# Reordering the setup of a graph network kernel: target numbers first, degree count and first table ahead of masks and positions

### What does this kernel compute?

```python
src, dst = with_self_loops(edge_index)          # 200,000 edges + one loop per node
deg  = segment_sum(ones_like(dst), dst)         # degree of each target
dinv = rsqrt(deg)
h    = x @ W
msg  = h[src] * (dinv[src] * dinv[dst])[:, None]
out  = segment_sum(msg, dst) + b
# layer 1: an edge network, added at source and target; layer 2: two such convolutions
# layer 3: three rounds of segment_sum(x[src] * edge_weight, dst), each with two matmuls and a batch norm
x = layernorm(x + layer(x))                     # after each of the four layers
```

### What does the change do?

Target numbers and the row before each partition's first (`before_c`) are loaded first, on a semaphore of their own, and the order test waits for these two only. After the degree one-hots VectorE takes the degree count, then splits the source numbers, then makes the scale and the table of phase 0; the source indices come behind the table, and masks, `summed` and node positions behind those. The wait for all loads stands ahead of the split of the source numbers. No operation is added or removed except waits.

```diff
--- before.py
+++ after.py
@@ -217,7 +217,7 @@
             W[name] = (sb("w_" + name, shape), ap, kind)
 
 
-        inputs_in = sem("inputs_in")
+        early_in, inputs_in = sem("early_in"), sem("inputs_in")
         zero_in = sem("zero_in")
         zero_made = sem("zero_made")
         consts = sem("consts")
@@ -302,8 +302,9 @@
 
         HT_EXTRA = {k: NC * max(0, k - 6) for k in TURNED}
 
-        LOADS = [(x_cur[:], x_nodes), (dst_i, dst_cols), (src_i, src_cols), (edge_w, weight_cols), (before_c, before),
-                 (first_b, first_row.partition_broadcast(P))]
+
+        EARLY = [(dst_i, dst_cols), (before_c, before)]
+        LOADS = [(x_cur[:], x_nodes), (src_i, src_cols), (edge_w, weight_cols), (first_b, first_row.partition_broadcast(P))]
         for name, (t, ap, kind) in W.items():
             LOADS.append((t[:], ap.partition_broadcast(P) if kind == "row" else ap))
 
@@ -314,6 +315,8 @@
 
         @block.sync
         def _(sp):
+            for dst, source in EARLY:
+                sp.dma_start(dst, source).then_inc(early_in, 16)
             for dst, source in LOADS:
                 sp.dma_start(dst, source).then_inc(inputs_in, 16)
             for name, source in (("src_cols", src_cols), ("src_row", src_row), ("time_cols", time_cols)):
@@ -424,6 +427,7 @@
                 sp.wait_ge(result_ready, c + 1)
                 sp.dma_start(out[:, at], x_cur[:, at]).then_inc(result_out, 16)
             sp.wait_ge(result_out, 16 * NC)
+            sp.wait_ge(early_in, 16 * len(EARLY))
             sp.wait_ge(inputs_in, 16 * len(LOADS))
             sp.wait_ge(copies_in, 48)
             sp.wait_ge(zero_in, 32)
@@ -977,6 +981,7 @@
                     ts(digit_hot, iota_f, digit_col, None, ALU.is_equal).then_inc(digit_ready, 1)
 
                 v.wait_ge(cols_in, 16)
+                v.wait_ge(inputs_in, 16 * len(LOADS))
                 for q, source in enumerate((src_i, dst_i, edge_w, time_i)):
                     then(nc.vector.tensor_copy(edges[:, :, q], source))
                 for d in range(2):
@@ -1033,7 +1038,7 @@
             step.up(ts(tri[:], iota_f[:], part_f[:], None, ALU.is_ge))
             step.up(ts(low[:], iota_f[:], part_f[:], None, ALU.is_lt))
             step.up(ts(upper[:], iota_f[:], part_f[:], None, ALU.is_gt))
-            v.wait_ge(inputs_in, 16 * len(LOADS))
+            v.wait_ge(early_in, 16 * len(EARLY))
 
 
             step.up(tt(col_f[:, 1:T], dst_i[:, 1:T], dst_i[:, 0:T - 1], ALU.is_lt))
@@ -1071,12 +1076,38 @@
                     hot(hot_lo[:, h], dst_lo, bass.ds((i * 2 + h) * U, U), P)
                     hot(hot_hi[:, h], dst_hi, bass.ds((i * 2 + h) * U, U), J).then_inc(hot_ready, 1)
 
+            v.wait_ge(counted, 1)
+            step.up(ts(small[:, 0], ps_out[:, 0, 0:J], 1.0, None, ALU.add))
+            step.up(nc.vector.tensor_copy(deg_dst[:], ps_out[:, 0, 0:J]))
+            settle()
+            v.sem_inc(deg_ready, 1)
+            v.sem_inc(root_ready, 1)
+            v.wait_ge(inputs_in, 16 * len(LOADS))
             parts(src_i, src_lo, src_hi)
+            v.wait_ge(root_in, 1)
+            settle()
+            step.up(nc.vector.reciprocal(small[:, 7], dinv[:]))
+            settle()
+            step.up(nc.vector.tensor_copy(dinv[:], small[:, 7]))
+            settle()
+
+            def make_table(kind, chunk, c):
+
+                if kind == "scaled":
+                    tt(split(own[:, chunk]), split(x_cur[:, chunk]), per_node(dinv, c * C), ALU.mult).then_inc(own_ready, 1)
+                else:
+                    nc.vector.tensor_copy(own[:, chunk], x_cur[:, chunk]).then_inc(own_ready, 1)
+
+            with v.Fori(0, NC) as c:
+                make_table("scaled", bass.ds(c * (C * F), C * F), c)
             step.up(nc.vector.scalar_tensor_tensor(src_idx, src_lo, float(J), src_hi, ALU.mult, ALU.add))
+            settle()
+            for s in range(S):
+                nc.vector.tensor_copy(idx[:, s], src_idx[:, s * U:(s + 1) * U]).then_inc(idx_ready, 1)
+            step.up(nc.vector.tensor_copy(src_idx_pad[:, T:T + S * U], src_idx[:, 0:S * U]))
             step.up(nc.vector.scalar_tensor_tensor(first_idx, dst_lo[:, 0:1], float(J), dst_hi[:, 0:1], ALU.mult, ALU.add))
             step.up(tt(col_f, dst_i, dst_i[:, 0:1].to_broadcast([P, T]), ALU.is_equal))
             settle()
-            step.up(nc.vector.tensor_copy(src_idx_pad[:, T:T + S * U], src_idx[:, 0:S * U]))
             step.up(nc.vector.tensor_reduce(out_of_order[:, 0:1], col_f, AX.X, ALU.add))
             step.up(tt(chain, first_b, dst_i[:, T - 1:T].to_broadcast([P, P]), ALU.is_equal))
             settle()
@@ -1089,16 +1120,9 @@
             step.up(nc.vector.tensor_copy(mask_pad[:, T:T + S * U], mask[:, 0:S * U]))
             for s in range(S):
                 step.up(nc.vector.tensor_copy(mask_g[:, s], mask[:, s * U:(s + 1) * U]))
-                nc.vector.tensor_copy(idx[:, s], src_idx[:, s * U:(s + 1) * U]).then_inc(idx_ready, 1)
             v.sem_inc(summed, S)
 
 
-            v.wait_ge(counted, 1)
-            step.up(ts(small[:, 0], ps_out[:, 0, 0:J], 1.0, None, ALU.add))
-            step.up(nc.vector.tensor_copy(deg_dst[:], ps_out[:, 0, 0:J]))
-            settle()
-            v.sem_inc(deg_ready, 1)
-            v.sem_inc(root_ready, 1)
             v.wait_ge(cum_ready, 1)
             step.up(nc.vector.memset(small[:, 2], 1.0))
             step.up(nc.vector.tensor_copy(small[:, 4], ps_last[:, 1, P:P + J]))
@@ -1119,19 +1143,7 @@
             settle()
             step.up(ts(node_idx[:, 0:J], small[:, 4], float(ZERO_ROW), None, ALU.add))
 
-            v.wait_ge(root_in, 1)
             settle()
-            step.up(nc.vector.reciprocal(small[:, 7], dinv[:]))
-            settle()
-            step.up(nc.vector.tensor_copy(dinv[:], small[:, 7]))
-            settle()
-
-            def make_table(kind, chunk, c):
-
-                if kind == "scaled":
-                    tt(split(own[:, chunk]), split(x_cur[:, chunk]), per_node(dinv, c * C), ALU.mult).then_inc(own_ready, 1)
-                else:
-                    nc.vector.tensor_copy(own[:, chunk], x_cur[:, chunk]).then_inc(own_ready, 1)
 
             CENTER_STEPS = 5
 
@@ -1525,9 +1537,6 @@
                 norm_layer("scaled")
 
             for k in range(PHASES):
-                if k == 0:
-                    with v.Fori(0, NC) as c:
-                        make_table("scaled", bass.ds(c * (C * F), C * F), c)
                 if k == 6:
                     v.sem_inc(o_taken, 2)
                 add_runs(k, weighted=k >= 6)
```

### What does the profiler show before the change?

The page is one execution under the profiler, slowest core; times in us unless marked ns, Lnnn a source line. Parts: engine busy times, 40 slices in busy tenths (PEclk is TensorE's granted clock), DMA queues, the critical chain, the costliest instruction groups (busy, mean ns, idle before and its releaser), DMA issues. The chain is left out here.

```text
span 25218.3 us, 143427 instructions
## 1 busy us (share of the span) xinstructions
PE 2068.0 (8%) x10124; PEld 1662.2 (7%) x10124; DVE 8876.1 (35%) x31525; ACT 930.5 (4%) x1379; POOL 18546.2 (74%) x18343
## 2 busy tenths in 40 slices
PE   2002000000100021111111200010010010001001
PEld 2001000000100021111111200000010010001001
DVE  5332222222222356666666422222233322332333
ACT  0000000000000011111111000000000000000000
POOL 4777777777777778888888477777767767776775
PEclk9999999999999965555555555555555555555555
DMA  3222222222222145455555322222212212221221
GB/s 130 52 52 52 79 79 77 71 78 79 57 52 52 44 115 104 103 102 104 103 102 104 119 52 52 51 51 52 52 48 52 52 46 52 52 52 44 52 52 42
DMA packets 1143023, 1743.23 MB, mean 69 GB/s; under 512 B 390041, under 2 KB 609059, under 8 KB 1142800
## 3 DMA queue, kind: packets, MB, share of 16 engines
q0 software_dynamic: 763520, 710.75, 17.5%
q1 hardware_dynamic: 379456, 1032.02, 11.3%
HBM read 868.05 MB, written 876.33 MB: 69 GB/s over the span
## 5 line engine op out<-in xcount | busy, mean ns | idle before, releaser
L464 POOL DMA_INDIRECT rows<-table,idx x14112 | 13427.5, 951 | 4915.6 <-issue 4915.6
L1179 DVE SCALAR_TENSOR_TENSOR rows<-rows,mask_g 128x64 f32<-128x64 f32 x14112 | 4021.8, 285 | 9324.2 <-DMA rows<-table,idx 7547.1
L513 POOL DMA_INDIRECT by_src<-big,add_idx x1568 | 2525.8, 1611 | 493.7 <-issue 476.4
L499 POOL DMA_INDIRECT rows<-table_s,idx x1568 | 1512.8, 965 | 478.5 <-issue 456.1
L1171 DVE TENSOR_TENSOR rows<-rows,edge_w 128x896 f32<-128x896 f32 x336 | 367.0, 1092 | 3361.2 <-DMA rows<-table,idx 3361.2
L656 PE MATMUL ps_last<-rows,chain 128*128 128x64 f32 x18 | 6.1, 445 | 16042.0 <-DVEq L1192 16042.0
L488 POOL DMA_INDIRECT agg<-partial,nidx x882 | 865.7, 982 | 289.6 <-issue 245.5
L769 PE MATMUL ps_main<-big,own 128*128 128x128 f32 x3136 | 727.7, 426 | 4263.1 <-ACT big L911 4263.1
L656 PEld LDWEIGHTS ps_last<-rows,chain 128*128 128x128 f32 x18 | 4.5, 312 | 16043.5 <-DVEq L1192 16043.5
L769 PEld LDWEIGHTS ps_main<-big,own 128*128 128x128 f32 x3136 | 679.3, 329 | 4311.6 <-issue 4311.6
L825 ACT COPY carry_rows<-ps_last 128x64 f32<-128x64 f32 x9 | 1.9, 213 | 18062.0 <-PE ps_last L656 18062.0
(11 more groups left out here) (186 smaller groups left out, 4706.3 us busy)
## 6 DMA issues: line engine op xcount, KB each, us to landing
partial<-rows SPq DMA_DIRECT2D x1008, 448.0 KB, 2.5
rows<-table,idx POOLq DMA_INDIRECT x14112, 2.5
fill_t<-zeros SPq DMA_DIRECT2D x224, 448.0 KB, 3.3
big<-sorted_src_row SPq DMA_DIRECT2D x196, 512.0 KB
big<-fill_t SPq DMA_DIRECT2D x196, 512.0 KB
partial<-own SPq DMA_DIRECT2D x196, 512.0 KB, 2.8
by_src<-zeros SPq DMA_DIRECT2D x112, 448.0 KB, 5.1
big<-by_src SPq DMA_DIRECT2D x112, 448.0 KB
```

The lines of the kernel that those rows point to most:

```text
L464: pool.indirect_dma_start(out=rows[:, s, u * F:(u + 1) * F], out_offset=None, in_=table, in_offset=bass.IndirectOffsetOnAxis(ap=idx[:, s, ...
L499: pool.indirect_dma_start(out=rows_s[:, h, u * H:(u + 1) * H], out_offset=None, in_=table_s, in_offset=bass.IndirectOffsetOnAxis(ap=idx1[: ...
L513: pool.indirect_dma_start(out=by_src[u], out_offset=bass.IndirectOffsetOnAxis(ap=add_idx[:, h, u:u + 1], axis=0), in_=merged[:, h, u * H:( ...
L1179: step.up(nc.vector.scalar_tensor_tensor(rows[:, s, u * F:(u + 1) * F], before, mask_g[:, s, u:u + 1], rows[:, s, u * F:(u + 1) * F], ALU. ...
```

### What were the times without the change?

| what | value |
|---|---|
| time, median of 3 runs | 25185.66 us (25185.55 to 25186.79) |
| profiled execution: its own time, its span | 25220.11 us, 25218.3 us |
| GpSimd busy | 18546.2 us, 74% |
| VectorE busy | 8876.1 us, 35% |
| TensorE busy | 2068.0 us, 8% |
| GpSimd gathers of phases 0 to 8 (L464) | 14112, 951 ns each |
| VectorE run sums (L1179) | 14112, 285 ns each |

### What happened to the run time?

New time over old: 0.9987, so close to no change.

| what | before | after |
|---|---|---|
| time, median of 22 runs each | 25185.95 us | 25151.3 us (25145.5 to 25164.68) |
| profiled execution: its own time, its span | 25220.11, 25218.3 us | 25164.68, 25162.8 us |
| order test starts | 29.34 us | 5.82 us |
| table of phase 0 starts | 258.10 us | 223.86 us |
| first gather starts | 273.33 us | 240.64 us |

The ratio is 0.9987, 95% interval [0.9981, 0.9993]: 34.65 us or 0.14% faster. The first gather starts 32.69 us earlier, which is nearly all of it. The two profiled executions differ by more, 55.5 us; the one before was 34 us above its own median, so the two traces are compared up to the first gather only.

What follows compares the result with a forecast made beforehand. The prediction took VectorE's setup to bound the kernel until the first gather, and GpSimd's gathers from there. Its terms, 24 + 11 - 1.5 = 33.5 us (0.13%), gave 25152 us, range 25135 to 25169.

Steps and rivals of the forecast that it cites:

- The kernel is bound by setup until the first gather, and what is saved there comes off the end.: Before GpSimd's first gather at 273.33 us: VectorE's setup bounds the kernel; its savings come off the end nearly whole.
- The order test starts near 5 us, 24 us earlier.: Start of setup: the test waits for two loads at the queue's head, moving all behind it up about 24 us (19 to 26).
- The table comes 11 us sooner behind the one-hots.: From the end of the one-hots to the table: 7.5 us instead of 18.55, a gain of 11.
- The gather loses about 1.5 us to the masks.: Table to first gather: table, indices and masks before `summed` take 16.2 us against 15.2, so the gather loses about 1.5.
- Node positions hide.: After `summed`: node positions hide behind the first group's gathers; no size given.
- The feared slower end: Gathers shifted against the stores: 14,112 with a mean of 951 ns get 4 ns longer each, 56 us, ending near 25208 us.
- the three terms: Setup up to the first gather: order test 24 us, table 11 us, masks ahead of the gather -1.5 us; sum 33.5 us.

### Why was the prediction right?

The change made the kernel 34.65 us faster (25185.95 to 25151.3 us, ratio 0.9987, interval [0.9981, 0.9993]), where 33.5 us were forecast. The main cause: GpSimd has no gather to run until VectorE's setup is through, and setup lets the first one start 32.69 us sooner (at 240.64 instead of 273.33 us). Of that, 23.5 us come from the order test, which waits for two loads at the head of the queue instead of for all, and 10.7 us from the table, which comes sooner behind the one-hots; the masks take 1.55 us back. Step by step:

- **"The kernel is bound by setup until the first gather, and what is saved there comes off the end."** Held. With the loads changed alone, the first gather came 23.3 us earlier and the kernel took 28.4 us less; with the order changed alone it was 8.5 us and 15.3 us. Each moved time agrees with its moved gather within its interval; the 5 to 7 us left over in each are not resolved. When nine clears of a buffer not yet in use, ahead of the order test, put the first gather of the changed kernel back to 272.78 us, most of the gain was gone: 10.3 us were left against the kernel before on that chip, with an interval that includes zero. Layer 1's scatter-adds were 11.2 us shorter there than in the changed kernel with `summed`, a semaphore that the first gather waits for, raised ahead of the masks, on the same chip, which would account for them; why they were shorter is open.
- **"The order test starts near 5 us, 24 us earlier."** It started at 5.82, 23.5 earlier. The size of the target numbers was the ground for the estimate, 4.5 us to land, and they took 4.0; but the last to land was the 0.5 KB load of `before_c` issued behind them, 4.6 us after its issue and about 1 us after the target numbers. The two misses cancel in part. With a semaphore of their own but their old places in the queue the two loads let the test start at 16.93, so the gain is about half the semaphore's (12.4 us) and half the queue's (11.1 us).
- **"The table comes 11 us sooner behind the one-hots."** 7.76 us were measured where 7.5 were forecast, against 18.5 before: 10.7 us. VectorE now waits 1.57 us for the tail of the count, and the square root hides behind the split of the source numbers.
- **"The gather loses about 1.5 us to the masks."** Table to first gather took 16.78 us, against 15.23. With `summed` raised ahead of the masks it was 15.22 again, so the masks are the cause. The size is in part luck: the forecast's own figures (16.2 less 15.2) give 1.0 us, and the other half had no figure behind it. In the trace the last mask copy ends 16.36 us behind the start of the table, and the gather starts 0.42 us after that.
- **"Node positions hide."** They were done at 242.78 us, before the first rows were summed at 260.23.
- **The feared slower end**, 4 ns more on each of 14,112 gathers, did not come: the mean was 950 ns, and 951 before. A nanosecond is not read from that, as kernels with parts of the change or with clears added had 951 to 954 in four traces on one chip and 949 in two on another.

The sum of the three terms by the traces is 23.5 + 10.7 - 1.55 = 32.7 us; the remaining 2 us of 34.65 lie inside the interval (18 to 48 us).

### What carries over to other kernels?

When an engine paces the whole kernel and first waits for setup, count from the trace what stands between the start and its first instruction: work moved behind that point comes off the end nearly whole (34.65 us for 32.69 here), and a load that is needed first should be first in the queue and on a semaphore of its own. Look again at every semaphore that the moved work raises: here `summed`, a count of free buffers, became the last wait because the masks in front of it had been moved. When the forecast gain is 0.1%, compare medians on one chip and the moved start in the trace; two profiled spans can differ by more than the change.

### What did the runs show of the hardware?

- Chips differ by more than this change: the kernel before took 25254.45 us on one and 25188.23 us on another. In the profiles q0, the queue that carries GpSimd's DMAs, took 17.4 to 17.6% of the engines' span in four runs on the first and 14.8% in two on the second. The changed kernel with clears in front had 17.4% on the first and 14.8% on the second, so the 17.5% before and 14.8% after need no effect of the change.
- GpSimd's first gather took longer while VectorE worked: 1.11 us with VectorE idle (kernel before), 1.22 us under the node positions (changed kernel), 1.45 us under the masks (`summed` raised early). The second took 0.94, 1.01 and 0.94 us, though in the last of these the node positions ran beside it, so work on VectorE does not always lengthen a gather. The Trainium skill's page "SBUF — State Buffer" (section Who interferes with whom) says that a VectorE instruction with two inputs in SBUF contends, over a port pair that the two engines share, with a GpSimd instruction that reads SBUF. The 1.45 us are compatible with that, since the comparison that makes the masks has two such inputs; no run here separates it from other causes.
- The 1568 scatter-adds of layer 1 took 1611 to 1614 ns in the mean in the six traces without added clears, 1604 with nine clears in setup, 9 ms earlier, and 1594 with 32: up to 27 us less in all. No run tells why.
- A higher granted clock of TensorE brought no gain that shows in this stretch of layer 1. From 8850 to 8900 us TensorE was busy 43.37 us in the changed kernel and 43.90 us in the one that left the two loads at their old places in the queue, at 1.00 (2.4 GHz) in both. From 9000 to 9150 us, with TensorE busy about 20 of 150 us, the changed kernel still had 1.00, the other 0.53, near the lower level (1.2 GHz); but GpSimd was busy 121.5 and 121.0 us and ran 94 and 96 instructions. The rows are of 9000 to 9150 us (busy us and instructions of PE, PEld, DVE, ACT and POOL, granted clock, DMA share, GB/s), the changed kernel first, then the other:

```profile
9000.00:9150.00 150.00, 19.17 (x82) 17.87 (x83) 93.21 (x366) 18.02 (x24) 121.51 (x94) 1.00 0.48 101
```

```profile
9000.00:9150.00 150.00, 22.52 (x96) 20.93 (x96) 93.09 (x368) 18.44 (x24) 121.03 (x96) 0.53 0.51 104
```
